# Interleaving the transposes of an attention step with the matmuls of its half chunk

### Which function is being tuned?

```python
xn = group_norm(x, gn_gamma, gn_beta)                 # 32 groups
qkv = jnp.einsum('oc,bchw->bohw', qkv_w, xn) + qkv_b[None, :, None, None]
q, k, v = jnp.split(qkv, 3, axis=1)                   # each to (b, heads, 64, 1024)
attn = jnp.einsum('bhdt,bhds->bhts', q, k) * scale    # scale = 1/8
attn = jax.nn.softmax(attn, axis=-1)
h_attn = jnp.einsum('bhts,bhds->bhdt', attn, v).reshape(b, c, h, w)
h_attn = jnp.einsum('oc,bchw->bohw', proj_w, h_attn) + proj_b[None, :, None, None]
return x + h_attn
```

### What was edited?

The matmuls of a half chunk come from a generator. The block of a step issues a transpose, then one matmul (two for v), then the next transpose, and so on; the first transpose comes first, and one or two transposes come last. The wait for the evacuated bank, which stood between the transposes and the chunk, now stands behind the first transpose of an even step. The other engines' programs are unchanged.

```diff
--- before.py
+++ after.py
@@ -828,7 +828,7 @@
             XN = {"h": xn_hi, "l": xn_lo}
             ON = {"h": on_hi, "l": on_lo}
 
-            def chunk_half(kind, what, half, par=0, bank=None):
+            def chunk_matmuls(kind, what, half, par=0, bank=None):
 
                 bank = mix[:] if bank is None else bank
                 if kind == V:
@@ -836,10 +836,10 @@
                     s = 2 * j + half
                     for n, (a, w) in enumerate(TERMS):
                         for c in range(CB):
-                            mm = pe.matmul(bank[:, half * 256:(half + 1) * 256], XN[a][:, c, s * P:(s + 1) * P],
-                                           WTT[w][:, c, 2 * C + g * 256:2 * C + (g + 1) * 256],
-                                           start=(n == 0 and c == 0), stop=(n == 2 and c == CB - 1))
-                    return mm
+                            yield pe.matmul(bank[:, half * 256:(half + 1) * 256], XN[a][:, c, s * P:(s + 1) * P],
+                                            WTT[w][:, c, 2 * C + g * 256:2 * C + (g + 1) * 256],
+                                            start=(n == 0 and c == 0), stop=(n == 2 and c == CB - 1))
+                    return
                 t = tiles_of(kind, what)
                 h = KINDS[what[1]][1] if kind == QK else what // 4
                 for e in range(6 * half, 6 * half + 6):
@@ -848,7 +848,11 @@
                         rhs = XN[a][:, c, h * HALF:(h + 1) * HALF]
                     else:
                         rhs = ON[a][:, bass.ds(par * (CB * T) + (c * T + h * HALF), HALF)]
-                    mm = pe.matmul(bank, WTT[w][:, c, t * P:(t + 1) * P], rhs, start=(e == 0), stop=(e == 11))
+                    yield pe.matmul(bank, WTT[w][:, c, t * P:(t + 1) * P], rhs, start=(e == 0), stop=(e == 11))
+
+            def chunk_half(kind, what, half, par=0, bank=None):
+                for mm in chunk_matmuls(kind, what, half, par, bank):
+                    pass
                 return mm
 
             def group_sums(b):
@@ -872,14 +876,17 @@
                 for r in range(2):
                     pe.wait_ge(s_stk[r], 192 * (pairno + 1))
 
-            def step_transposes(K, buf, waits):
+            def step_transposes(K, place, waits, between):
+
                 for half in range(2):
                     if waits:
                         pe.wait_ge(s_plo, 2 * K - 1 + half)
                     for j in range(4):
                         s = 4 * half + j
-                        tp = pe.transpose(tr[:, half, j, :], prob[:, buf, s * P:(s + 1) * P], ident[:])
-                    tp.then_inc(s_tr, 1)
+                        between(s)
+                        tp = pe.transpose(tr[:, half, j, :], prob[:, place, s * P:(s + 1) * P], ident[:])
+                        if j == 3:
+                            tp.then_inc(s_tr, 1)
 
             def prob_v(ubuf, u, i):
 
@@ -924,20 +931,30 @@
                 for k in range(STEPS):
                     K, u, i, m = STEPS * b + k, k // 4, k % 4, k // 2
 
-                    def chunk():
+                    def block(waits):
+
                         if not active(b, m):
+                            step_transposes(K, k % 2, waits, lambda s: None)
                             return
                         kind, db, what = slot(b, m)
+                        each = 12 if kind == V else 6
+                        steps = chunk_matmuls(kind, what, k % 2, parity(b + 1))
                         c = number(b, m)
-                        if k % 2 == 0:
-                            pe.wait_ge(s_ev, c)
-                            if kind == QK and m == 24:
-                                pe.wait_ge(s_xlo, CB * (b + 2))
-                            if kind == PROJ:
-                                pe.wait_ge(s_on, UNITS * b)
-                        mm = chunk_half(kind, what, k % 2, parity(b + 1))
-                        if k % 2:
-                            mm.then_inc(s_chunk, 1)
+
+                        def between(s):
+                            if s == 1 and k % 2 == 0:
+                                pe.wait_ge(s_ev, c)
+                                if kind == QK and m == 24:
+                                    pe.wait_ge(s_xlo, CB * (b + 2))
+                                if kind == PROJ:
+                                    pe.wait_ge(s_on, UNITS * b)
+                            for e in range(each):
+                                if 1 + e * 7 // each == s:
+                                    mm = next(steps)
+                                    if e == each - 1 and k % 2:
+                                        mm.then_inc(s_chunk, 1)
+
+                        step_transposes(K, k % 2, waits, between)
 
                     def values():
 
@@ -966,11 +983,10 @@
                         if (k + 2) % 16 == 0:
                             pair_ready(PAIRS * b + (k + 2) // 16)
                         step_scores(k + 2, k % 2)
-                    step_transposes(K, k % 2, not (first and k == 0))
+                    block(not (first and k == 0))
                     if k == 36 and not last:
                         pe.wait_ge(s_norm, UNITS * b + u - 1)
                         group_sums(b + 1)
-                    chunk()
                     if k % 2 == 0:
                         values()
 
```

### What did one profiled run look like?

How to read it: one execution, slowest core, us unless ns; L and a number is a source line. 1 busy time by engine, 2 the same in 40 slices (tenths; PEclk the granted TensorE clock), 3 DMA queues, 4 the chain that set the end, 5 groups by cost and what they waited for, 6 DMA issues and landing times.

```text
span 4246.6 us, 94434 instructions
## 1 busy us (share of the span) xinstructions
PE 4119.6 (97%) x32872; PEld 3082.4 (73%) x32872; DVE 3249.9 (77%) x5705; ACT 2628.5 (62%) x4673; POOL 1287.9 (30%) x1483
## 2 busy tenths in 40 slices
PE   5999999999999999999999999999999999999998
PEld 3767677776777767777677777767777677776875
DVE  7787877878777786877878777787777877778775
ACT  4666666666666666666666666666666666666664
POOL 2232322323223232232323223232232322323222
PEclk9999999999999999999999999999999999999999
DMA  3222332322322222322323323223232232223131
GB/s 114 61 73 52 84 83 61 90 56 76 81 75 76 71 75 66 85 72 69 80 57 92 80 59 100 49 80 83 62 89 59 75 79 75 76 71 80 41 90 50
DMA packets 173361, 313.22 MB, mean 74 GB/s; under 512 B 31297, under 2 KB 31297, under 8 KB 172865
## 3 DMA queue, kind: packets, MB, share of 16 engines
q1 hardware_dynamic: 172864, 306.83, 27.6%
HBM read 71.84 MB, written 33.55 MB: 25 GB/s over the span
## 4 chain that ended last, share of the span: by engine, by line
PE 85%; DVE 9%; issue 4%; ACT 1%; DVEq 0%; DMA 0%; SPq 0%; ACTq 0%; POOLq 0%; POOL 0%
PE scores L867 21%; PE mix L851 20%; PE tr L881 18%; PE acc L890 16%; PE mix L839 7%; DVE pt_lo L443 3%; PE acc L898 2%; DVE small L437 2%; DVE xs L391 2%; DVE rb L455 1%; ACT prob L731 0%; DVE xstat L384 0%; ACT fl L724 0%; DVE onorm L462 0%; DMA xs<-in_x 0%
## 5 line engine op out<-in xcount | busy, mean ns | idle before, releaser
L737 ACT ACTIVATE pt_hi<-tr 128x512 f16<-128x512 f32 x2048 | 1116.2, 595 | 1334.7 <-PE tr L881 1330.8
L437 DVE TENSOR_REDUCE small<-scores 128x1 f32<-128x1024 f32 x1024 | 1249.9, 1221 | 900.4 <-PE scores L867 893.9
L443 DVE SCALAR_TENSOR_TENSOR pt_lo<-tr,pt_hi 128x512 f16<-128x512 f32 x2048 | 1308.6, 680 | 4.5 <-ACT pt_hi L737 2.9
L731 ACT ACTIVATE prob<-scores,small 128x1024 f32<-128x1024 f32 x1024 | 1146.4, 1120 | 175.2 <-DVE small L437 174.8
L881 PE MATMUL tr<-ident,prob 128*128 128x128 f32 x8192 | 1078.3, 274 | 33.1 <-DVE pt_lo L443 32.3
L881 PEld LDWEIGHTS tr<-ident,prob 128*128 128x128 f32 x8192 | 950.9, 140 | 205.2 <-DVE pt_lo L443 72.4
L867 PE MATMUL scores<-k_hi,q 128*128 128x512 f32 x2048 | 939.0, 458 | 24.3 <-issue 22.0
L867 PE MATMUL scores<-k_lo,q 128*128 128x512 f32 x2048 | 809.3, 395 | 0.0
L890 PE MATMUL acc<-pt_hi,v_hi 128*64 128x256 f16 x4096 | 578.8, 279 | 3.0 <-DVE onorm L464 2.4
L644 POOL CAST hs<-fl 128x512 fp32r<-128x512 f32 x252 | 153.7, 610 | 1396.0 <-ACT fl L724 1278.2
L890 PE MATMUL acc<-pt_lo,v_hi 128*64 128x256 f16 x4096 | 566.3, 273 | 0.0
(11 more groups left out here) (109 smaller groups left out, 4003.9 us busy)
## 6 DMA issues: line engine op xcount, KB each, us to landing
k_hi<-hs SPq DMA_DIRECT2D x504, 128.0 KB, 2.3
k_lo<-fl SPq DMA_DIRECT2D x504, 128.0 KB, 2.4
xs<-in_x SPq DMA_DIRECT2D x16, 2048.0 KB, 7.6
q<-hs SPq DMA_DIRECT2D x256, 128.0 KB, 2.3
hs<-in_x SPq DMA_DIRECT2D x128, 256.0 KB, 2.5
out<-hs SPq DMA_DIRECT2D x128, 256.0 KB, 2.0
q<-fl SPq DMA_DIRECT2D x252, 128.0 KB, 2.3
pt_hi<-in_L_conv_qkv_w SPq DMA_DIRECT2D x12, 256.0 KB, 2.9
```

The lines of the kernel that those rows point to most:

```text
L437: dve.tensor_reduce(nmax[:, buf:buf + 1], scores[:, buf, :], AX.X, ALU.max, negate=True).then_inc(s_max, 1)
L443: dve.scalar_tensor_tensor(out=pt_lo[at], in0=tr[:, half], scalar=P_SCALE, in1=pt_hi[at], op0=ALU.mult, op1=ALU.subtract).then_inc(s_plo, 1)
L731: act.activation(prob[:, buf, :], scores[:, buf, :], ACT.Exp, bias=nmax[:, buf:buf + 1], scale=1.0, accum_out=sums[:, ubuf, i:i + 1]).then ...
L737: act.activation(dst, tr[:, half], ACT.Copy, scale=P_SCALE).then_inc(s_phi, 1)
```

### How long did it take before?

| | |
|---|---|
| median of 3 runs | 4248.03 us (4246.65 to 4249.47) |
| the profiled execution: span | 4246.6 us |
| TensorE matmul busy | 4119.6 us (97%) |
| VectorE busy | 3249.9 us (77%) |
| ScalarE busy | 2628.5 us (62%) |
| chain that ended last | TensorE 85%, VectorE 9%, issue 4%, ScalarE 1% |
| granted TensorE clock | full but for a tenth or less in all 40 slices |
| TensorE's longest sum of waits in the steps | the transposes, 32.3 us in all, for the low parts of `tr` |

### What happened to the run time?

New time over old: 1.177, so slower.

The changed kernel takes 4997.6 us (median, 4997.11 to 4999.61) where the kernel before takes 4247.3 us in the same comparison: a ratio of 1.177, with a 95% interval of 1.175 to 1.178. That is 750 us more, or 1.51 us for each of the 496 pairs of an odd step and the even step behind it that have a chunk between them.

The account below looks back on a forecast made before the run. TensorE was taken to bound the kernel, busy for 97% of the span. 4248 + 828 (added waiting) - 223 (saved on transposes) = 4853, about 4850 us, in a range of 4690 to 5100.

Parts of the forecast that it names:

- The stall: At the next chunk's first matmul, TensorE waits for ScalarE's evacuation of the bank: 1.67 us a pair, 828 us.
- Two shifts and one slack: Around the bank's evacuation: copy 1.30 us later, TensorE's wait 0.76 us earlier, against 0.48 us of slack between them.
- The gain: Transposes' weight loads hide behind the longer matmuls they alternate with: 0.45 us saved a pair of steps, 223 us.
- The strongest way to a faster kernel: On TensorE, alternating hides the transposes wholly: 1.74 us a pair, 863 us, giving 4213 us; chance of faster 0.04.

### Why was the prediction right on the way and short on the size?

The main cause: the change keeps TensorE waiting, in every pair of steps, for ScalarE to copy the finished chunk out of the single bank `mix`. It does so because the last transpose of the odd step now ends with the half chunk, and ScalarE's fixed order puts the copy of the second half of the transposes and an exponential ahead of that evacuation. The wait is 694 us on record in the changed kernel and 6.5 us in the one before. With the alternation kept and only the evacuation moved ahead of the second copy, the kernel took 4282 us instead of 4998, against 4250 before.

**The stall, predicted at 1.67 us a pair: right in its mechanism, a little too large.** The forecast moved the last transpose of the odd step back by the length of its half chunk, 1.30 us, let copy, exponential and evacuation follow one another, and moved the chunk's wait 0.76 us forward on TensorE, with 0.48 us of slack between. In the trace after, the second copy starts 2.37 us after the first transpose of the odd step, as forecast; the exponential 0.49 us later (forecast 0.54), the evacuation 1.09 us after that, and the chunk waits 1.59 us. Over all pairs the kernel lost 1.51 us a pair, 750 us. The recorded waits sum to 693.6 us in 500 places. Each is short by about 0.16 us, the part of the transpose ahead of it that is pipeline tail (its record lasts 0.27, the next instruction can start after 0.11), which makes 774 us. Counted by starts, what comes beyond 0.109 us behind each transpose sums to 778 us in the changed kernel and 29 us in the one before, and the difference, 749 us, is the whole loss: the chunk's wait also replaced about 20 us of small waits that the transposes had before.

**Two shifts and one slack: right.** That the copy comes 1.30 us later and the wait 0.76 us earlier, less 0.48 us of slack, can be tested apart. Alternating only in even steps, which leaves only the wait moved forward, cost 171 us, 0.35 us a pair; alternating only in odd steps, which leaves only the late last transpose, cost 378 us, 0.76 a pair. A loss that went by the number of alternated steps would have been the same in both.

**The gain, predicted at 0.45 us a pair or 223 us: wrong, it is zero.** The step that failed is the reading of the transposes' weight loads. They last 140 ns on record while transposes start 0.109 us apart, and the forecast took that for a sign that the loads might set the pace. It counted on transposes at half their time once the loads lie behind longer matmuls. After the change the loads do lie there, and a transpose still takes 0.109 us, one transpose and one matmul 0.33 us together, as in separate groups. Where the f16 matmuls of a chunk were cut to 128 columns they started 0.056 us apart although each loaded new weights, with loads of 98 ns on record: a load's recorded length overlaps its neighbours and is no measure of pace. So the load of its own weights does not set the transpose's 0.109 us. What does is not shown: most likely the transpose itself, but a slow load of the next weights right behind a transpose is not excluded. Without this term the forecast would have been 4248 + 828 = 5076 us, 78 us above the measured 4998; with it, 4850, 148 us below. With an exact stall the forecast would have been 223 us too low; that the stall was taken too large made up 78 us of it, by luck.

**The strongest way to a faster kernel** was that alternating hides the transposes wholly, which would have given 4213 us. Nothing of it appeared: even with the stall removed the alternating kernel is 0.8% slower than the one before, not faster.

### What carries over to other kernels?

Before work is spread out among other work on one engine, look at what the engine behind it does with the last piece: spreading delays the last piece by the length of what is put in between, and an in-order engine delays everything that it has queued behind that piece, here an evacuation that the first engine needs back. Add up the shift and the slack on both sides of each single buffer; here a copy 1.30 us later and a wait 0.76 us earlier stood against less than 0.5 us of slack. Take a gain from hidden weight loads only from a row in which the load is hidden already, for instance the same instruction behind a long one, and not from the recorded length of the load.

### What did the runs show of the hardware?

The matmul behind a transpose of 128 f32 columns starts 0.109 us after it, whether the transpose's weights were loaded in a row with others or behind a longer matmul, 0.07 us ahead of its start. f16 matmuls of 128 columns, with a new weight load each, start 0.056 us apart, and those of 512 columns about 0.217. The granted clock was 1.00 in the stretches shown, the level of 2.4 GHz. For the f16 matmuls the Trainium skill, "TensorE: Matmul & The Clock Gate", section "Back-to-back issue gap", gives 134 cycles for 128 columns as the gap of a matmul taken by itself, about 56 ns at 2.4 GHz; the trace agrees with its 56 ns. The same section puts a stream of loads and matmuls of 128 columns at about 81 ns a matmul; here the measurement decides, and it is 56.
